# First mixer's gate products: the context's ahead of the layernorm, x's behind it, four row groups in a row

### Which function is being tuned?

```python
def _L0_xattn_ref(q, k, v, igate_w, igate_b, fgate_w, fgate_b, out_w):
    gi = jnp.concatenate([q, k, v], axis=-1)
    ig = (gi @ igate_w.T + igate_b).transpose(0, 2, 1)
    fg = (gi @ fgate_w.T + fgate_b).transpose(0, 2, 1)
    ...
    log_f = jax.nn.log_sigmoid(fg)
    cs = jnp.cumsum(log_f, axis=-1)
    ...

x = x + _L0_xattn_ref(_layernorm(x, axis=-1), ctx_1024, ctx_1024, L0_xattn_igate_w, ...)
x = x + _L0_ffn_ref(_layernorm(x, axis=-1), ...)
x = x + _L1_xattn_ref(ctx_1024, _layernorm(x, axis=-1), ...)
x = x + _L1_ffn_ref(x, ...)
```

### What does the change do?

The helper `gates` no longer takes one tile. It is called once with the context ahead of the layernorm, and once with `hT` when all eight tiles of it are there; each call makes 16 products, with the forget gate first, and `j`, the group of 32 rows, runs innermost. The first call starts the sums, the second ends them. The layernorm's transposes now go through the looped form of `pe_layernorm` (the part behind `if then is not None`). Only TensorE's program changes.

```diff
@@ pe_mixer
             pe.wait_ge(s_gsum, START + 1)
             pe.wait_ge(s_ctxT, START + 64)
 
-            def gates(n):
-                j, half = n // 2, n % 2
-                pe.wait_ge(s_hT, START + n + 1)
-                cols = slice(n * W, (n + 1) * W)
-                for g in range(2):
-                    dst = bank[2 + 2 * g + half][32 * j:32 * j + 32, :]
-                    nc.tensor.matmul(dst, gw[:, 0, g, :], hT[:, cols], start=True, stop=False)
-                    last = nc.tensor.matmul(dst, gkv[:, g, :], ctxT[:, cols], start=False, stop=True)
-                if n == NW - 1:
-                    last.then_inc(s_gates, 1)
-
-            pe_layernorm(pe, 0, then=gates)
+            def gates(source, weights, first):
+                for g in (1, 0):
+                    for half in range(2):
+                        for j in range(GROUPS):
+                            n = 2 * j + half
+                            last = nc.tensor.matmul(bank[2 + 2 * g + half][32 * j:32 * j + 32, :], weights(g),
+                                                    source[:, n * W:(n + 1) * W], start=first, stop=not first,
+                                                    skip_group_check=True)
+                return last
+
+            gates(ctxT, lambda g: gkv[:, g, :], True)
+            pe_layernorm(pe, 0)
+            pe.wait_ge(s_hT, START + NW)
+            gates(hT, lambda g: gw[:, 0, g, :], False).then_inc(s_gates, 1)
```

### What did one profiled run look like?

How to read it: one execution, slowest core, us unless ns; L and a number is a source line. 1 busy time by engine, 2 the same in 40 slices (tenths; PEclk the granted TensorE clock), 3 DMA queues, 4 the chain that set the end, 5 groups by cost and what they waited for, 6 DMA issues and landing times.

```text
span 1919.8 us, 53167 instructions
## 1 busy us (share of the span) xinstructions
PE 1340.1 (70%) x18191; PEld 919.5 (48%) x18240; DVE 1104.1 (58%) x3563; ACT 870.2 (45%) x2032; POOL 565.7 (29%) x728
## 2 busy tenths in 40 slices
PE   3456645778488888888888888881687773069980
PEld 1145512555255555555555555531355541069970
DVE  3457766454656666666666666667555557314342
ACT  0222220342266565656565656552444442068870
POOL 0035524205023333333333232300233310670506
PEclk9755567999699999999999999995799996589995
DMA  5011120311500000000000000000000003132222
GB/s 190 8 31 33 33 66 28 83 49 55 197 1 0 0 0 0 0 0 0 0 0 0 0 0 0 0 1 0 1 0 0 0 0 110 37 106 82 66 71 77
DMA packets 72308, 63.51 MB, mean 33 GB/s; under 512 B 13401, under 2 KB 62816, under 8 KB 72018
## 3 DMA queue, kind: packets, MB, share of 16 engines
q1 hardware_dynamic: 66130, 50.51, 8.4%
q0 software_dynamic: 6144, 12.60, 2.1%
HBM read 37.53 MB, written 25.56 MB: 33 GB/s over the span
## 4 chain that ended last, share of the span: by engine, by line
PE 36%; issue 22%; DVE 21%; ACT 11%; POOL 5%; DMA 2%; DVEq 1%; ACTq 1%; SPq 0%; POOLq 0%
PE banks L1307 5%; DVE ctxT L1492 5%; ACT ctxT L1408 4%; PE banks L1271 4%; PE banks L1985 4%; PE banks L1973 4%; DVE arow L1512 2%; PE banks L1315 2%; PE banks L1328 2%; DVE rs L1506 2%; PE banks L1676 2%; POOL scratch_slots L2183 2%; ACT prb L1765 2%; ACT al L1412 2%; POOL rows L2193 1%
## 5 line engine op out<-in xcount | busy, mean ns | idle before, releaser
L1408 ACT ACTIVATE ctxT<-ctxT 128x640 f32<-128x640 f32 (+2 forms) x512 | 307.2, 624 | 92.9 <-DVE ctxT L1492 88.4
L1492 DVE TENSOR_TENSOR ctxT<-fT,banks 128x256 f32<-128x256 f32 (+2 forms) x384 | 243.0, 633 | 5.4 <-PE banks L1285 5.4
L1307 PE MATMUL banks<-ctxT,vrow 128*32 128x128 f32 x4096 | 215.5, 278 | 34.3 <-ACT ctxT L1408 34.3
L1600 POOL TENSOR_TENSOR ctxT<-fT,hw 128x640 f32<-128x640 f32 x128 | 161.2, 1259 | 98.4 <-ACT hw L1416 91.3
L1307 PEld LDWEIGHTS banks<-ctxT,vrow 128*32 128x32 f32 x4096 | 125.6, 109 | 84.6 <-ACT ctxT L1408 69.2
L1585 POOL TENSOR_TENSOR hT<-stateT,unit 128x32 f32 (+1 forms) x128 | 32.2, 251 | 415.9 <-DVE stateT L1538 415.9
L1321 PE MATMUL banks<-ctx_tok,alT 128*32 128x128 f32 x4096 | 138.4, 276 | 0.2 <-DVE alT L1503 0.2
L1902 POOL TENSOR_TENSOR kblk<-kT,headmask 128x512 f32<-128x512 f32 x64 | 69.5, 1108 | 226.9 <-PE banks L1667 116.7
L1321 PEld LDWEIGHTS banks<-ctx_tok,alT 128*32 128x32 f32 x4096 | 104.0, 109 | 13.6 <-DVE alT L1503 0.3
L542 PE MATMUL banks<-ident,ln_out 128*128 128x128 f32 x128 | 25.0, 330 | 111.7 <-DVE ln_out L524 111.7
L1521 DVE SCALAR_TENSOR_TENSOR ca<-tz,Call 128x32 f32<-128x32 f32 x128 | 24.5, 192 | 123.4 <-ACT tz L1419 123.4
(11 more groups left out here) (321 smaller groups left out, 3132.9 us busy)
## 6 DMA issues: line engine op xcount, KB each, us to landing
scratch_slots<-land SPq DMA_DIRECT2D x2, 2560.0 KB, 14.9
scratch_outs<-sortT SPq DMA_DIRECT2D x4, 1280.0 KB, 6.0
wexp<-in_wexp SPq DMA_DIRECT2D x1, 4112.0 KB
vraw<-in_ctx SPq DMA_DIRECT2D x64, 64.0 KB, 2.2
wexp<-in_wexp SPq DMA_DIRECT2D x1, 3072.0 KB, 11.0
scratch_slots<-sortd SPq DMA_DIRECT2D x1, 3072.0 KB, 12.6
sortd<-scratch_slots SPq DMA_DIRECT2D x4, 768.0 KB, 8.2
scratch_outs<-sortd SPq DMA_DIRECT2D x4, 768.0 KB, 4.1
```

Of the source, the lines that this page charges most:

```text
L1307: last = nc.tensor.matmul(bank[2 + h][row:row + HB, 0:P], vrow[:, B - 2 - r:B - 2 - r + HB], ex[:, b:b + 2, :].rearrange("p b t -> p (b t) ...
L1408: nc.scalar.activation(e, e, ACT.Tanh).then_inc(s_ex, 1)
L1492: nc.vector.tensor_tensor(to, projections, projected, ALU.add).then_inc(s_pre, 1)
L1600: nc.gpsimd.tensor_tensor(to, projections, projected, ALU.add).then_inc(s_preP, 1)
```

### What were the times without the change?

| what | value |
| --- | --- |
| time, median of 3 runs | 1925.26 us (1920.63 to 1926.39) |
| the profiled execution: time, span | 1921.59 us, 1919.8 us |
| TensorE (matmul) busy | 1340.1 us, 70% |
| VectorE busy | 1104.1 us, 58% |
| ScalarE busy | 870.2 us, 45% |
| GpSimd busy | 565.7 us, 29% |
| TensorE on the chain that ended last | 36% of the span |

### Faster or slower?

| | before | changed kernel |
| --- | --- | --- |
| median | 1925.53 us (1920.63 to 1926.39, 4 runs) | 1909.3 us (1908.72 to 1910.89, 4 runs) |
| profiled execution: time, span | 1921.59 us, 1919.8 us | 1908.72 us, 1906.9 us |

The account below looks back on a forecast made before the run. TensorE was taken to bound the stretch up to the gates: last layernorm copy at 46.1 us, plus 3.4 and 1.1, ends the gates at 50.7 instead of 67.0, 16.3 us less, for 1909 us, range 1903 to 1917.

Parts of the forecast that it names:

- The main cause: Gate products ahead of the first layernorm: the 16 of the context start at 18.1 us, done by 25, off the path.
- Four column groups at once: Gate products: 512-column instructions run four at a time, as 128-column ones do; 16 products take 3.4 us at full clock.
- The layernorm by itself: First layernorm: 14.8 us from the deviations to the last transpose, as in its third use, ending at 45.4 us.
- the x products behind the layernorm: After the first layernorm's last copy: 16 products add 3.4 us and about 1.1 for a slow start; gates end at 50.7.
- no overlap, but full clock: Gate products: none overlap, clock full; gates end near 59 us and the gain is 8 us.
- no overlap and half clock: Products behind the layernorm: 16 take 27.4 us from 46.1, ending at 73.5, for 1932 us; chance of slower 0.02.

### Why was the prediction right, and the term that it mis-sized?

**The main cause.** Most of the gate products no longer stand on the path between the first layernorm and the chain that follows the gates. Before, all 32 products stood there one behind another, 0.86 us each at full clock, 27.5 us, and about 29 in the trace, where the first took twice as long; ScalarE could copy the gates at 67.15 us. After, the 16 products of the context run from 18.0 to 24.2 us, where TensorE would wait for VectorE's statistics, and the 16 of x run four instructions at a time and take 6.1 us. The layernorm itself, 14.5 us, now shows on the path. The gates are copied from 51.90 us. That is 15.25 us sooner, next to 16.2 us between the medians (1925.53 to 1909.3 us).

**Where the 15.25 us come from.** Three runs take the change apart:

- With the context ahead, and x kept tile by tile inside the layernorm without overlap, the gates ended (ScalarE's copy of them started) at 53.1 us and the kernel took 1909.8 us, as fast as the changed kernel within the interval. Taking the context off the path is thus worth 14.0 us by itself, and the rest of the change 1.2 more.
- With all 32 products behind the layernorm, four instructions at a time, they ended at 54.6 us and the kernel took 1910.2 us. The overlap by itself is worth 12.5 us, and the context's place 2.7 more.
- With both moves but four neighbouring products in the same column group, so that only two instructions ran at a time, they ended at 57.0 us, and the kernel took 1916.5 us. Behind the layernorm, with the half clock that it leaves, that loses 3.9 us against x inside it; with four at a time it wins 1.2.

So placement and overlap are largely substitutes here: either alone gives 14.0 or 12.5 us at the gates, both 15.25, not the sum.

**Four column groups at once.** The prediction took the rate of 128-column instructions in the recurrence (four at a time) for 512 columns. It holds: with the clock kept up, 32 instructions took 3.64 us, where one after another at 0.43 they need 13.7; a factor of 3.8. The Trainium skill, "TensorE: Matmul & The Clock Gate", Part 3: Packing small matmuls — row/col tiling, has matmuls on different 32x32 tiles of the array run at the same time, the output's 32 PSUM partitions being what selects the columns; this case agrees. The same section has matmuls start strictly in program order. The run with four neighbouring products, eight instructions, to a group differs: 32 instructions took 11.7 us there, two at a time but for the first and the last four. In strict order an overlap would come only at the three changes of group; an estimate from this run's own durations, 29 turns, 6 of them at 0.86 us and 23 at 0.43, gives 15 us. The measurement decides.

**The layernorm by itself.** The third layernorm's 14.8 us from the deviations to the last transpose was used for the first. Measured: 30.42 to 44.93, 14.5 us. Right, and with transposes at half clock as expected.

**The step that was mis-sized: the x products behind the layernorm.** They were put at 3.4 us at full clock plus 1.1 for a slow start, 4.5 in all, after the 16 products behind the third layernorm. They took 6.1 us. The granted clock fell while TensorE idled ahead of the layernorm and was 0.50 until past 50 us, about 5 of the 6.1 us: in the layernorm TensorE worked 2.15 us of every 3.57 and its clock stayed at 1.2 GHz, and it came back this late. With the pauses filled by useless products the clock stayed at 1.00, the same instructions took 3.64 us and the kernel 1903.1 us. So the half clock costs about 2.4 us there, not 1.1. The layernorm's last copy came 0.4 us sooner than reckoned, which hid part of the miss: gates at 51.9 instead of the forecast 50.7.

**The total.** Forecast were 1909 us and 16.3 us less; measured were 1909.3 and 16.2. That is closer than the steps were, and in part luck: the gates came 1.2 us later than forecast, and what the later stages take differs by more than that from trace to trace. The stretch in question gave 15.25 us against the first trace of before and 16.3 against a second (68.16 to 51.90), and the spans of those two traces were 12.9 and 17.6 us above the changed kernel's. The later stages vary by some us: the second layer's attention took 333.5 and 332.6 us in two traces of before and 336.2 in the changed kernel, with the granted clock below full in two stretches:

```profile
1395.00:1445.00 50.00, 40.11 (x450) 25.34 (x457) 29.33 (x72) 22.54 (x48) 16.35 (x17) 0.97 0.00 0
...
1520.00:1545.00 25.00, 20.76 (x224) 12.94 (x228) 14.29 (x35) 10.76 (x24) 8.17 (x8) 0.93 0.00 0
```

The same code of the second layer took 333.4 us in the kernel with x inside the layernorm, 333.4 with all products behind it and 332.2 with the pauses filled, and 335.1 with four neighbouring products to a group. So two of seven traces show the loss. Whether the changed kernel always has it stays open, as it has one trace, and so does why these two have it.

**The two ways out.** One was: no overlap, but full clock, so that the gates end near 59 us and the gain is 8 us. Its own terms give 59.8 (46.1 and 13.7) and a gain of 7.2. The nearest run, with four neighbouring products to a group, ended the gates at 57.0 and was 9 us faster than the kernel before, though it had half clock for 5 us, since two instructions ran at a time. The other way out was no overlap and half clock, for 1932 us: the half clock came true, the missing overlap did not.

### What carries over to other kernels?

Work whose inputs are ready early belongs in an engine's idle stretch ahead of the stage that needs it. What that is worth depends on how fast the work runs where it stood: 14.0 us here with the other products left as they were, 2.7 us once the products overlapped. Products with 32 columns of weights that follow each other on the path should go to different groups of 32 rows of PSUM: with the groups in turn 32 instructions took 3.6 us at full clock, one after another they need 13.7. Before a stream of matmuls is costed, look at the clock in the stage ahead of it: after a stage that leaves TensorE pausing, 32 instructions took 6.1 us instead of 3.6, and filling the pauses was worth 4.5 us at the gates.

### What did the runs show of the hardware?

- TensorE ran instructions of different column groups together even where eight for each group stood in a row: two at a time, for 24 of 32 instructions. The 32 took 11.7 us, partly at half clock, against 13.7 one after another at full clock, and 3.6 with groups in turn.
- In the changed kernel four instructions of 512 columns ran at a time at either clock: 6.05 us for 32, mostly at half clock, and 3.64 at full clock.
- TensorE busy 2.15 us of every 3.57 did not bring the clock up over the 13 us of the first layernorm; with the pauses filled but for 0.57 us in every 3.12 it stayed at full.
